# Loading the first quarter of mixed modes in two halves of output channels, and parting two channel mixings behind the first finish

### Which function is being tuned?

```python
def _spectral_conv(x, w):
    B, Cin, H, W = x.shape
    x_ft = jnp.fft.rfft2(x, norm='ortho')
    out = jnp.einsum('bixy,ioxy->boxy', x_ft[:, :, :M1, :M2], w.astype(x_ft.dtype))
    out_ft = jnp.zeros((B, w.shape[1], H, W // 2 + 1), dtype=x_ft.dtype)
    out_ft = out_ft.at[:, :, :M1, :M2].set(out)
    return jnp.fft.irfft2(out_ft, s=(H, W), norm='ortho')
...
for sw, cw, cb in ((sw0, cw0, cb0), (sw1, cw1, cb1), (sw2, cw2, cb2), (sw3, cw3, cb3)):
    x1 = _spectral_conv(x, sw)
    x2 = jnp.einsum('bchw,oc->bohw', x, cw) + cb[None, :, None, None]
    x = _gelu(x1 + x2)
```

### What was edited?

The first quarter of `V` is no longer loaded in four transfers but in eight, each with half of the output channels. The first halves of both queues are issued ahead of the second halves and have a semaphore of their own. The transform back over H starts on the first halves, and waits for the second halves at its fourth step. Behind the first `finish`, `channels(8)` waits for one GELU less and goes first, the six steps of the third quarter follow, and `channels(9)` comes after them.

```diff
+        def load_v(eng, qd, i, c0=0, c1=MODES * CH, loaded=None):
             for kr in range(2):
                 p0 = 8 * kr + 4 * (qd // 2) + 2 * i + qd % 2
-                src = S[p0:p0 + 113:16, :].rearrange("p (a f) -> p a f", a=5)
-                c0 = i * MODES * CH
-                eng.dma_start(V[qd][KR * kr:KR * kr + KR, c0:c0 + MODES * CH], src).then_inc(v_loaded[qd], 16)
+                src = S[p0:p0 + 113:16, :].rearrange("p (a f) -> p a f", a=5)[:, :, c0:c1]
+                dst = V[qd][KR * kr:KR * kr + KR, i * MODES * CH + c0:i * MODES * CH + c1]
+                eng.dma_start(dst, src).then_inc(loaded or v_loaded[qd], 16)
+
+        def load_first_v(eng, i):
+            load_v(eng, 0, i, 0, MODES * CH // 2, v_first)
+            load_v(eng, 0, i, MODES * CH // 2, MODES * CH)
...
-                load_v(sp, 0, 0)
+                load_first_v(sp, 0)
...
-                    pe.wait_ge(v_loaded[qd], 64 * (l + 1))
+                    pe.wait_ge(v_loaded[qd] if qd else v_first, 64 * (l + 1))
                     for k in steps:
                         n = 8 * qd + k
+                        if n == 3:
+                            pe.wait_ge(v_loaded[0], 64 * (l + 1))
...
                 finish(0)
+                pe.wait_ge(x_ready, l * 32 + 24 + 12)
+                channels(8)
+                back_over_h(2, range(2, 8))
                 pe.wait_ge(x_ready, l * 32 + 24 + 14)
-                channels(8)
                 channels(9)
-                back_over_h(2, range(2, 8))
                 back_over_h(3)
...
-                load_v(act, 0, 1)
+                load_first_v(act, 1)
```

More of the change, by code:

```diff
@@ L167, in build @@
         mix_ps, s_sb = sem("mix_ps"), sem("s_sb")
-        v_loaded = [sem(f"v_loaded{i}") for i in range(QUADS)]
+        v_loaded, v_first = [sem(f"v_loaded{i}") for i in range(QUADS)], sem("v_first")
         z_ps, z_dve, z_act, o_ps = sem("z_ps"), sem("z_dve"), sem("z_act"), sem("o_ps")
@@ L315, in z_step @@
             return dst[:, :, :, 4 * k:4 * k + 4], bank(Z_RING[n % 2])[0:VR, :].rearrange("p (o r h) -> p h r o", o=4, r=2)
-        def load_v(eng, qd, i):
+        def load_v(eng, qd, i, c0=0, c1=MODES * CH, loaded=None):
             for kr in range(2):
                 p0 = 8 * kr + 4 * (qd // 2) + 2 * i + qd % 2
-                src = S[p0:p0 + 113:16, :].rearrange("p (a f) -> p a f", a=5)
-                c0 = i * MODES * CH
-                eng.dma_start(V[qd][KR * kr:KR * kr + KR, c0:c0 + MODES * CH], src).then_inc(v_loaded[qd], 16)
+                src = S[p0:p0 + 113:16, :].rearrange("p (a f) -> p a f", a=5)[:, :, c0:c1]
[4 more added lines that the diff above has]
+            load_v(eng, 0, i, MODES * CH // 2, MODES * CH)
         tail_w = W_ALL[:, 0:TAIL_WORDS]
@@ L765, in _ @@
                         spread(n)
+                    pool.wait_ge(v_first, 64 * (l + 1))
                     for qd in range(QUADS):
@@ L804, in _ @@
             sp.dma_start(tail_w, t["tail_w"]).then_inc(tail_loaded, 16)
+            sp.wait_ge(v_first, 64 * LAYERS)
             for qd in range(QUADS):
```

### Where does the old version spend its time?

One profiled execution on the slowest core, in us unless ns is written; L12 is line 12 of the kernel. 1 busy time (PEld: TensorE's weight loads), 2 busy tenths in 40 slices (PEclk: granted clock), 3 DMA queues, 4 the chain that ended last, 5 costly groups with the idle time before them and its releaser, 6 DMA issues.

```text
span 652.0 us, 28505 instructions; the slowest of 8 cores (636.4 to 652.0 us)
## 1 busy us (share of the span) xinstructions
PE 558.4 (86%) x13517; PEld 419.3 (64%) x13517; DVE 278.4 (43%) x437; ACT 265.3 (41%) x402; POOL 237.4 (36%) x135
## 2 busy tenths in 40 slices
PE   5287498889999889999988999997799999987994
PEld 2136495767789767778967777895777733233563
DVE  4278945202574621267462026645212100068548
ACT  0265221244474113447312444731144487743542
POOL 2277806237470706747071665506000000034001
PEclk8587788899999889999998999999799999978988
DMA  3500011310000041000014100001500000000000
GB/s 89 144 31 3 2 47 45 123 44 4 4 8 4 22 143 45 4 5 8 3 35 132 44 4 4 9 4 43 203 4 4 5 2 2 0 0 1 1 1 16
DMA packets 7353, 21.04 MB, mean 32 GB/s; under 512 B 1028, under 2 KB 2436, under 8 KB 7076
## 3 DMA queue, kind: packets, MB, share of 16 engines
q1 hardware_dynamic: 6788, 18.39, 9.6%
q10 hardware_dynamic: 384, 0.82, 0.5%
q0 software_dynamic: 64, 0.00, 0.1%
HBM read 12.40 MB, written 0.26 MB: 19 GB/s over the span
## 4 chain that ended last, share of the span: by engine, by line
PE 67%; DVE 12%; DMA 7%; issue 6%; POOL 3%; SPq 2%; ACT 2%; ACTq 0%; DVEq 0%; POOLq 0%
PE ps L920 20%; PE ps L950 9%; PE ps L883 8%; PE ps L863 8%; PE ps L929 8%; PE ps L992 5%; DMA arena<-x 4%; DVE arena L1093 3%; DMA modes<-modes 3%; PE ps L978 3%; PE ps L906 2%; DVE modes L289 2%; ACT arena L1053 2%; PE ps L381 1%; PE ps L395 1%
## 5 line engine op out<-in xcount | busy, mean ns | idle before, releaser
L289 POOL TENSOR_TENSOR modes<-arena 128x1024 f32<-128x1024 f32 x50 | 120.4, 2437 | 76.7 <-DVE arena L1093 40.8
L920 PE MATMUL ps<-arena,modes 128*32 128x128 f32 x4096 | 128.9, 282 | 14.0 <-DMA modes<-modes 10.4
L920 PEld LDWEIGHTS ps<-arena,modes 128*32 128x32 f32 x4096 | 113.2, 113 | 35.2 <-DMA modes<-modes 14.7
L1172 DVE COPY arena<-ps 128x512 f32<-128x512 f32 x64 | 44.3, 692 | 182.8 <-PE ps L920 110.9
L950 PEld LDWEIGHTS ps<-arena 64*64 64x64 f32 x4096 | 76.6, 135 | 34.6 <-issue 33.6
L1053 ACT ACTIVATE arena<-ps,arena 128x1024 f32<-128x1024 f32 x64 | 70.2, 1114 | 63.5 <-PE ps L950 63.5
L1048 ACT ACTIVATE arena<-ps 128x512 f32<-128x512 f32 x64 | 38.2, 597 | 135.6 <-PE ps L920 135.6
L863 PE MATMUL ps<-arena 128*64 128x80 f32 x2048 | 78.5, 240 | 16.0 <-DVE arena L1093 15.3
L863 PEld LDWEIGHTS ps<-arena 128*64 128x64 f32 x2048 | 76.2, 144 | 19.6 <-DVE arena L1093 11.3
L950 PE MATMUL ps<-arena 64*64 64x64 f32 x4096 | 78.1, 219 | 11.0 <-issue 10.7
L1093 DVE STREAM_TRANSPOSE arena<-modes 128x1024 f32<-128x1024 f32 x64 | 74.0, 1212 | 13.8 <-PE ps L950 10.0
(11 more groups left out here) (139 smaller groups left out, 480.3 us busy)
## 6 DMA issues: line engine op xcount, KB each, us to landing
modes<-modes SPq DMA_DIRECT2D x56, 100.0 KB
arena<-sw SPq DMA_DIRECT2D x8, 640.0 KB, 5.4
arena<-x SPq DMA_DIRECT2D x5, 512.0 KB
arena<-tail_w SPq DMA_DIRECT2D x1, 1804.5 KB, 9.5
modes<-sw SPq DMA_DIRECT2D x4, 320.0 KB, 4.1
modes<-modes ACTq DMA_DIRECT2D x8, 100.0 KB
arena<-cwb SPq DMA_DIRECT2D x4, 64.5 KB, 1.8
arena<-x SPq DMA_DIRECT2D x1, 256.0 KB, 24.2
```

Of the source, the lines that this page charges most:

```text
L289: ops.tensor_tensor(halves[e % 6].rearrange("p (h w) -> p h w", w=32), src[:, 0], src[:, 1], ALU.subtract if odd else ALU.add).then_inc(do ...
L920: m = mm(bank(Z_RING[n % 2])[32 * part:32 * part + 32, 128 * c:128 * c + 128], V[qd][:, c0:c0 + 32], back_h[:, 128 * part:128 * part + 128 ...
L1172: nc.vector.tensor_copy(dst, src).then_inc(z_dve, 1)
```

### How long did it take before?

| what | before |
|---|---|
| time, median of 3 runs | 650.97 us (647.53 to 653.94) |
| the profiled execution's own time | 653.83 us |
| its span, slowest core | 652.0 us (cores from 636.4 to 652.0 us) |
| mean granted TensorE clock, slowest core | 0.932 of full speed (cores from 0.932 to 0.965) |
| TensorE busy with matmuls | 558.4 us, 86% |
| VectorE, ScalarE, GpSimd busy | 278.4, 265.3, 237.4 us |
| share of the last chain: TensorE, VectorE, DMA, issue | 67%, 12%, 7%, 6% |
| share of the last chain: the transfers `modes<-modes` | 3% |
| landing time of a transfer of 64.5 KB (`arena<-cwb`) | 1.8 us |

### What did the forecast say?

TensorE was taken to bound each layer from the channel mixing of the modes to its end, waiting for data at the head. Savings of 4 + 1 = 5 us gave 646 us, range 641 to 652 us.

### What happened to the run time?

Change in run time: -1.4%.

The kernel with the change takes 643.19 us (median of 6 runs) against 652.6 us of the kernel before, timed beside it: a ratio of 0.9863 with a 95% interval of 0.9822 to 0.9904, which is 6.3 to 11.6 us less. The profiled execution took 644.48 us; its slowest core, now core 6, has a span of 642.7 us (cores from 632.1 to 642.7 us) at a granted clock of 0.939. TensorE's busy time did not change (558.0 us, 87%); what fell is its waiting.

A forecast was written before the change was run, and what follows sets the result against it.

The forecast's parts named there:

- The wait for data: Head of the transform back over H: halving 400 KB to 200 KB saves about 1.0 us per layer, 4 us in all.
- a good part: Share of the 4.6 us between last issue and data, at that head, estimated as data and not fixed cost.
- The second halves land in time: Issued one issue pair later, needed three steps (about 3 us) after the transform's start; should land just in time.
- The rival: Doubled transfers land later, TensorE also stops at the fourth step: about 1 us per layer, 655 us; slower by over 1% 0.07.
- Parting the two channel mixings: Behind the first finish TensorE waits for one activation less: about 0.35 us in two or three layers, 1 us.

### Why the prediction held in time and was wrong in its two terms

**The main cause.** The change is faster because TensorE's first matmul of the transform back over H waits for 200 KB instead of 400 KB. Over four layers the time from the last cast of mixed modes to that matmul, called the head here, fell from 23.55 to 15.36 us, 8.2 us. With the halves alone, and the channel mixings left in their old place, the kernel took 642.13 us against 650.39 us, which is the whole gain.

**The wait for data was named rightly and its gain sized at half.** The prediction took 4.0 us for the four layers, 1.0 us each; measured were 2.05 us each. It had put about 4.6 us between the last issue and the data, and said that "a good part" of them is data, which halves when the bytes are halved. That mechanism held. The step that failed is the size of this part: a gain of 1.0 us makes it 2.0 us, and it was read from one transfer of 64.5 KB that lands in 1.8 us and comes from outside SBUF. The rate of the transfers in question stood in the trace of the kernel before: on core 3, in the third layer, while TensorE waited for these transfers, the windows show this (columns: stretch, length, busy us and count of TensorE, its weight loads, VectorE, ScalarE and GpSimd, then granted clock, DMA share, GB/s):

```profile
341.40:345.00 3.60, 0.00 (x0) 0.00 (x0) 0.00 (x0) 0.00 (x0) 0.00 (x0) 0.90 0.45 103
```

Four half transfers are 200 KB, that is 204,800 bytes; at 103 GB/s they are 2.0 us, which is what the head lost (5.60 to 3.48 us in the shortest case). The packets of the traces agree: with whole transfers as with halves the first one moves 1.29 us behind the last cast (median over all layers and cores), and the piece has landed about 5.2 us behind it with 400 KB and about 3.2 us with 200 KB. That is 3.9 and 1.9 us of data, 105 and 108 GB/s. The Trainium skill, "DMA: Bandwidth & Descriptors", section "Anatomy of one DMA — SWDGE (gpsimd) path", gives a transfer, on another path than this one, about 2.0 us of fixed time plus its bytes at 436 GB/s. By that rate, an estimate, 204,800 bytes would be worth 0.47 us; the trace disagrees, since these transfers moved at 103 GB/s.

**The second halves land in time, as forecast.** The stretch from the first matmul to the first finish, in which the wait for the second halves stands, took 77.92 us against 78.09 us, and TensorE stops at the fourth step in none of the four layers on any core. When the first piece was a quarter of the channels and the rest was awaited at the second step, TensorE stopped there everywhere, for 1.72 us in the second layer of core 1. Three steps of work, not one, are what covers the rest.

**The rival, doubled transfers that land later than whole ones because a fixed cost rules, did not come about.** The shortest head was 3.48 us with the halves, 5.60 us without.

**Competition was not the cause.** With the later quarters' transfers held back until the first quarter had landed, the head of the kernel before was still 5.57 us per layer against 5.89 us, 0.3 us less.

**Parting the two channel mixings was forecast to save 1 us and cost 1.5 us.** The stretch from the first finish to the second took 64.92 us before, 66.41 us with the whole change, 66.44 us with the parting alone and 64.91 us with the halves alone. In the profile of the parting alone two cores had a granted clock of 0.81 in the first layer; its cores 0 to 3 took 65.72 us, against 64.83 us before. The forecast took 0.35 us in two or three layers from a wait for ScalarE's GELU that it saw in the second layer. That wait is real and went away, but only the second and fourth layer had it. By layers, the stretch took:

```
layer                          1      2      3      4
before                     15.89  16.46  16.10  16.47
whole change               16.98  16.41  16.66  16.35
parting alone              17.27  16.44  16.54  16.17
parting alone, cores 0-3   16.78  16.41  16.48  16.06
```

The second and fourth layer gain up to 0.4 us, the first and third, which had nothing to gain, lose 0.4 to 1.1 us where the clock was not lowered. What the forecast left out is what the pair was worth as a pair, and what happens in the steps behind it. Before, the steps began 1.65 us after the finish in the first layer, with both mixings done; parted, they begin after 0.88 to 0.90 us, and the second mixing takes another 1.02 us between them (157.94 to 158.96 us on core 3 with the parting alone), 0.25 us more for the two. The rest lies within the six steps between the mixings, in the first layer in a gap for which the profile gives "issue" (0.34 us on core 3). The traces say more of it. In the first layer the gap begins 3.83 us after the finish (outside the two cores with the lowered clock), and its length goes with the landing of a packet of 16,384 bytes of the queue that the page calls "instruction": 0.34 us where that packet landed up to 2.85 us after the finish, 0.61 us where it landed at 2.92 to 3.16 us, 0.89 us in the one place where it landed at 3.3 us. All 39 gaps over 0.06 us in this stretch, in both kernels with the parting, end 1.3 to 1.6 us after such a landing, though these packets come about 3.8 us apart. With the mixings together there are two and one such gaps in the stretch (the kernel before and the halves alone). So TensorE seems to wait for its instructions there; no run tested it. With the parting alone the kernel took 655.26 us against 650.39 us, ratio 1.0085. Of those 4.9 us the 0.9 us above are located. On cores 0 to 3 that is all: over all runs their mean span rose from 642.8 to 643.6 us. On cores 4 to 7 it rose from 644.0 to 649.1 us, at a mean granted clock of 0.938 against 0.944, and what makes that is open.

**The sum.** The forecast was 4 + 1 = 5 us and 646 us. Measured were 643.19 us and a fall of 6.3 to 11.6 us. By the stretches it is 8.2 - 1.5 = 6.7 us. The total came near because one term was half its size and the other had the wrong sign. That is luck. The 6.7 us fit the mean span of the cores, which fell by 7.6 us over all runs (643.4 to 635.8 us). The 9.4 us between the two medians (652.6 and 643.19 us) are more, in part because the six runs of the kernel before had a median of 652.6 us; ten later runs of it had 650.39 us.

### What carries over to other kernels?

Where an engine waits for a transfer at the head of a stage, read the rate of that very transfer from the stretch in which the engine stands idle, and size the split by bytes at that rate; then choose the first piece so that the work on it covers the landing of the rest (here half, with three steps of work; a quarter, with one step, only moved the wait). Moving a piece of independent work into a run of matmuls gained here only in the layers where a wait had stood, and cost more in the others; look at each layer's gap before counting on it, and count what breaking the run costs.

### What did the runs show of the hardware that was not expected?

**A small first piece has a floor here.** Heads of 5.60, 3.48 and 2.92 us belong to first pieces of 400, 200 and 100 KB. The second halving brought about a quarter of the first. The packets tell the parts: in all three kernels the first packet moves 1.29 us (median) behind the last cast, and TensorE starts 0.35 us or more behind the landing. Between the two lie 3.9, 1.9 and 1.4 us. The last is more than half of 1.9 us because each queue has two issues to make (2.51 us for four on ScalarE's with the quarter), and with pieces this small fewer packets are under way, three to six instead of seven to eight. The Trainium skill, "DMA: Bandwidth & Descriptors", section "Anatomy of one DMA — SWDGE (gpsimd) path", gives a fixed time of about 2.0 us for a transfer on another path than this one. On these queues the two fixed parts come to about 1.6 us (1.29 and 0.35 us).

**These transfers kept the DMA engines busy for about half of their time.** While the first four transfers move, about eight packets are under way at a time (twelve at the most), and the window shown above, with TensorE idle, has a DMA share of 0.45 of 16 engines at 103 GB/s.

**TensorE's "issue" gaps go with the landing of its instructions.** From the first matmul of the transform back over H to the first finish, the gaps over 0.1 us that the profile calls "issue" add up to 3.2 us per core before and 5.4 us with the change, the longest 4.1 us. Within a layer their places are 127 or 128 matmuls apart, or twice that, and all 58 of them in these two kernels end 1.2 to 1.7 us after a packet of 16,384 bytes of the queue "instruction" has landed, the long ones too. No run changed the instructions' way, so this is read from the times alone; but such gaps are now larger than the wait for data that is left (3.4 us per core).

**At some heads TensorE's clock took over as the limit.** On core 6, in the second layer, the channel mixing ahead of the transform ran at a granted clock of 0.51 (the level of 1.2 GHz) from 220.6 to 225.8 us. The transform back over H started 4.84 us after the last cast, and no wait for data stands ahead of it. With the change this is so at 11 of the 32 heads (four layers on eight cores): the mixing runs at a mean granted clock of 0.52 to 0.64, and the transform follows it without a wait, in most places 4.0 us after the last cast. At the other 21 TensorE still waits for data, 0.36 to 1.76 us; where its clock was at 1.00, as on core 1 in the second layer, the head was 3.5 to 3.7 us, and 4.0 to 4.1 us in the first layer. Ahead of the low clock on core 6 the last matmuls of the mixing of modes had come in groups with gaps of 0.3 to 0.5 us, but on core 1, whose clock stayed up, there are gaps of 0.3 to 0.8 us too, so what decides is not shown. The kernel before has the same lower clock, 0.51 from 226.5 to 231.8 us on core 3, but there the data came later still (columns as above):

```profile
226.50:231.80 5.30, 5.30 (x25) 1.22 (x24) 0.29 (x1) 0.00 (x0) 0.00 (x0) 0.51 0.34 85
```

So what is left of the head is no longer the transfer alone, and a still earlier landing would help only at the heads where the clock is up.
